# Two-layer graph network on one core: exponentials beside halves of V, one product for sums and counts, transposes in the q banks

### What is the reference?

```python
# N = 6250 nodes, 512 features, 8 heads of 64, fp32
h = jnp.maximum(_layernorm(x, axis=-1), 0.0)
Q = (h @ Wq).reshape(N, H, d); K = (h @ Wk).reshape(N, H, d); V = (h @ Wv).reshape(N, H, d)
score = jnp.einsum('ehd,ehd->eh', K[src], Q[dst]) * scale
score = jnp.exp(jnp.clip(score, -5.0, 5.0))[..., None]
msg = V[src] * score
wV = jax.ops.segment_sum(msg, dst, num_segments=N)
Z = jax.ops.segment_sum(score, dst, num_segments=N)
h = h + (wV / (Z + 1e-06)).reshape(N, D)
# then batch norm over the nodes; x = x + that
```

### Which lines change?

A row of `kv_d` is now a half of K, a half of V, the other half of K, the other half of V. The exponentials are written over the last four columns of each half of K, beside the half of V, as fp32. One product of 260 columns for each group and half (four a step) adds both counts and sums into an accumulator `acc`, of which there are two of two banks; the separate product for the counts, the split of the exponentials into two parts and their buffers are gone. The transposed one-hots go into the q bank that their own step will use next, so the transpose of step s waits for the product with q of step s - 2. The start of a window clears its two banks with 260 columns each and no longer waits for the clip of the following step.

```diff
--- before.py
+++ after.py
@@ -47,11 +36,14 @@
     TCH = -(-(STEPS + U) // P)
     TS = TCH * P
     TAIL = (GROUPS + 1) * GE - E
+    HALF = D // 2
+    HH = HEADS // 2
+    ACC = HH + HALF
     OUTSIDE = 1 << 14
     PAIRS = WINDOWS // 2
     NB = 4
     FOURS = WINDOWS // NB
-    assert WINDOWS * WIDTH < 1 << 15 and N <= OUTSIDE and WINDOWS == 2 * PAIRS + 1 == NB * FOURS + 1 and TS <= 512 and GROUPS <= 512 and D == 512
+    assert WINDOWS * WIDTH < 1 << 15 and N <= OUTSIDE and WINDOWS == 2 * PAIRS + 1 == NB * FOURS + 1 and TS <= 512 and GROUPS <= 512 and D == 512 and ACC <= 512
 
     src_pad = nc.dram_tensor("src_pad", (GROUPS + 1, GE), I32).ap()
     dst_pad = nc.dram_tensor("dst_pad", (GROUPS + 1, GE), I32).ap()
@@ -268,9 +260,9 @@
                 nb = sb(ctx, "nb", [P, 2])
                 hT_hi = sb(ctx, "hT_hi", [P, 2, D], F32R)
                 hT_lo = sb(ctx, "hT_lo", [P, 2, D], F32R)
-                o_sb = sb(ctx, "o_sb", [P, 2, 2, D])
+                o_sb = sb(ctx, "o_sb", [P, 2, 4, HALF])
                 w_b = sb(ctx, "w_b", [P, KC, D])
-                w_st = (o_sb[:, :, :, :].rearrange("p a b d -> p (a b) d"), w_b)
+                w_st = (o_sb[:, :, :, :].rearrange("p a (k b) d -> p (a k) (b d)", b=2), w_b)
                 norm2 = x1[:, 0, :].bitcast(I32)
                 grow = h[:, :, :].bitcast(I32)
                 slots = sums[:, :].bitcast(F16)
@@ -404,7 +396,7 @@
                             dve.wait_ge(made, M * w + 2)
                             if later(w):
                                 dve.wait_ge(stored[par], 16 * i)
-                            nc.vector.tensor_copy(o_sb[:, par, 0, :], ps_o[par][1][:, :])
+                            nc.vector.tensor_copy(o_sb[:, par, 0:4:2, :], ps_o[par][1][:, :].rearrange("p (b d) -> p b d", b=2))
                             dve.wait_ge(q_high, w + 1)
                             nc.vector.tensor_tensor(q_part(w, 1), ps_o[par][0][:, :], q_part(w, 0), ALU.subtract).then_inc(by_dve, 1)
 
@@ -463,7 +455,7 @@
                             if later(w):
                                 act.wait_ge(stored[par], 16 * i)
                             nc.scalar.copy(q_part(w, 0), ps_o[par][0][:, :]).then_inc(q_high, 1)
-                            nc.scalar.copy(o_sb[:, par, 1, :], ps_o[par][2][:, :]).then_inc(by_act, 1)
+                            nc.scalar.copy(o_sb[:, par, 1:4:2, :], ps_o[par][2][:, :].rearrange("p (b d) -> p b d", b=2)).then_inc(by_act, 1)
 
                         norm(0, 0, 0)
                         norm(1, 0, 1)
@@ -1014,22 +1006,28 @@
             AHEAD = 4
             with ExitStack() as ctx:
                 kv = sb(ctx, "kv", [P, U, G, 2 * D])
-                hot = sb(ctx, "hot1", [P, U, G, P], F32R)
+                hot = sb(ctx, "hot1", [P, U, G, P])
                 hotT = sb(ctx, "hotT", [P, 2, G * P], F16)
                 score = sb(ctx, "score", [P, U, G * HEADS])
-                wgt = sb(ctx, "wgt", [P, U, G * HEADS])
-                parts = sb(ctx, "parts", [P, 4, G, 2, HEADS], F32R)
                 ps_q = [pb(ctx, f"ps_q{k}", [P, G * D]) for k in range(2)]
-                ps_h = pb(ctx, "ps_h", [P, 512])
-                pss = pb(ctx, "psa", [P, 2 * D])
-                psc = pb(ctx, "psw", [P, 512])
+                acc = pb(ctx, "acc", [P, 4 * D])
                 rows_in = sems("rows_in1_", U)
                 hot_made, turned, copied, expanded, multiplied = (
                     sem("hot_made1"), sem("hot_turned"), sem("hot_copied"), sem("expanded"), sem("multiplied"))
                 reduced, clipped, weighed, by_act, by_dve = (
                     sem("reduced"), sem("clipped"), sem("weighed"), sem("scaled_by_act"), sem("scaled_by_dve"))
-                ps_made, high = sem("ps_made1"), sem("weights_high")
+                ps_made = sem("ps_made1")
                 slots = sums[:, :].bitcast(F16)
+
+                def blocks(u):
+
+                    return kv[:, u, :, :].rearrange("p g (a c) -> p (g a) c", a=2)
+
+                def keys(u):
+                    return blocks(u)[:, :, 0:HALF]
+
+                def weights(u):
+                    return blocks(u)[:, :, HALF - HH:HALF]
 
                 def steps(i, u, delta):
 
@@ -1071,18 +1069,17 @@
                         def copy_hot(s, i, u):
                             act.wait_ge(turned, s + 1)
                             act.wait_ge(expanded, AHEAD + s - 1)
-                            nc.scalar.copy(hotT[:, u % 2, :], ps_h[:, 0:G * P]).then_inc(copied, 1)
+                            nc.scalar.copy(hotT[:, u % 2, :], ps_q[u % 2][:, 0:G * P]).then_inc(copied, 1)
 
                         def weigh(s, i, u):
                             act.wait_ge(clipped, s + 1)
-                            nc.scalar.activation(wgt[:, u, :], score[:, u, :], ACT.Exp).then_inc(weighed, 1)
+                            nc.scalar.activation(weights(u), score[:, u, :].rearrange("p (b h) -> p b h", h=HH), ACT.Exp).then_inc(weighed, 1)
                             act.wait_ge(weighed, s + 1)
-                            act.wait_ge(ps_made, s + U - 3)
-                            nc.scalar.copy(parts[:, u % 4, :, 0, :], wgt[:, u, :].rearrange("p (g h) -> p g h", g=G)).then_inc(high, 1)
                             for g in range(G):
                                 for h in range(HA):
-                                    v = kv[:, u, g, D + h * DH:D + (h + 1) * DH]
-                                    last = nc.scalar.mul(v, v, wgt[:, u, g * HEADS + h:g * HEADS + h + 1])
+                                    b = 2 * g + h // HH
+                                    v = blocks(u)[:, b, HALF + h % HH * DH:HALF + (h % HH + 1) * DH]
+                                    last = nc.scalar.mul(v, v, weights(u)[:, b, h % HH:h % HH + 1])
                             last.then_inc(by_act, 1)
 
                         def at(i, u):
@@ -1106,22 +1103,19 @@
                         def multiply(s, i, u):
                             dve.wait_ge(rows_in[u], 16 * G * (i + 1))
                             dve.wait_ge(expanded, AHEAD + s + 1)
-                            k = kv[:, u, :, 0:D]
-                            nc.vector.tensor_tensor(k, k, ps_q[u % 2][:, :].rearrange("p (g d) -> p g d", g=G), ALU.mult).then_inc(multiplied, 1)
+                            nc.vector.tensor_tensor(keys(u), keys(u), ps_q[u % 2][:, :].rearrange("p (b c) -> p b c", c=HALF),
+                                                    ALU.mult).then_inc(multiplied, 1)
 
                         def scale(s, i, u):
                             dve.wait_ge(weighed, s + 1)
-                            v = kv[:, u, :, D + HA * DH:2 * D].rearrange("p g (h d) -> p g h d", d=DH)
-                            w = wgt[:, u, :].rearrange("p (g h) -> p g h", g=G)[:, :, HA:HEADS]
-                            nc.vector.tensor_tensor(v, v, w.unsqueeze(3).to_broadcast([P, G, HEADS - HA, DH]), ALU.mult)
-                            dve.wait_ge(high, s + 1)
-                            nc.vector.tensor_tensor(parts[:, u % 4, :, 1, :], wgt[:, u, :].rearrange("p (g h) -> p g h", g=G),
-                                                    parts[:, u % 4, :, 0, :].bitcast(F32), ALU.subtract).then_inc(by_dve, 1)
+                            v = kv[:, u, :, 2 * D - (HEADS - HA) * DH:2 * D].rearrange("p g (h d) -> p g h d", d=DH)
+                            w = kv[:, u, :, D + HALF - (HEADS - HA):D + HALF]
+                            nc.vector.tensor_tensor(v, v, w.unsqueeze(3).to_broadcast([P, G, HEADS - HA, DH]), ALU.mult).then_inc(by_dve, 1)
 
                         def reduce(s, i, u):
                             dve.wait_ge(multiplied, s + 3)
-                            nc.vector.tensor_reduce(score[:, u, :].rearrange("p (g h) -> p g h", g=G),
-                                                    kv[:, u, :, 0:D].rearrange("p g (h d) -> p g h d", h=HEADS),
+                            nc.vector.tensor_reduce(score[:, u, :].rearrange("p (b h) -> p b h", h=HH),
+                                                    keys(u).rearrange("p b (h d) -> p b h d", d=DH),
                                                     AX, ALU.add).then_inc(reduced, 1)
 
                         def clip(s, i, u):
@@ -1129,9 +1123,9 @@
                             nc.vector.tensor_scalar(score[:, u, :], score[:, u, :], -5.0, 5.0, ALU.max, ALU.min).then_inc(clipped, 1)
 
                         def flush(at, par):
-                            nc.vector.tensor_reduce(sums[:, ds(at + D, HEADS)], psc[:, 0:2 * HEADS].rearrange("p (t h) -> p h t", t=2),
-                                                    AX, ALU.add)
-                            nc.vector.tensor_copy(sums[:, ds(at, D)], pss[:, ds(par, D)])
+                            ended = acc[:, ds(par * 2, 2 * D)].rearrange("p (a c) -> p a c", a=2)
+                            nc.vector.tensor_copy(sums[:, ds(at + D, HEADS)].rearrange("p (a h) -> p a h", a=2), ended[:, :, 0:HH])
```

(22 more changed lines are left out.)

### What does the profiler show before the change?

One profiled execution on the slowest core, in us unless ns is written; L12 is line 12 of the kernel. 1 busy time (PEld: TensorE's weight loads), 2 busy tenths in 40 slices (PEclk: granted clock), 3 DMA queues, 4 the chain that ended last, 5 costly groups with the idle time before them and its releaser, 6 DMA issues. The chain is left out here.

```text
span 3545.7 us, 59651 instructions
## 1 busy us (share of the span) xinstructions
PE 2925.5 (83%) x11648; PEld 1495.4 (42%) x11649; DVE 2381.9 (67%) x4592; ACT 1625.2 (46%) x6212; POOL 1870.1 (53%) x1929
## 2 busy tenths in 40 slices
PE   4987777767777774999999999999999999999860
PEld 2442222222222221788874444444444444444410
DVE  4643333333333334555548999999999999999976
ACT  2530000000000001222228999999999999999830
POOL 1017777777777772111116555555555555555376
PEclk9997777787777776999999999999999999999985
DMA  2447777777777773344439898898988888898648
GB/s 88 146 143 207 207 207 207 207 208 207 208 208 208 207 207 120 135 149 149 148 132 334 311 312 307 311 314 309 310 310 309 310 307 311 311 310 309 232 139 284
DMA packets 263475, 828.03 MB, mean 234 GB/s; under 512 B 35237, under 2 KB 35239, under 8 KB 263402
## 3 DMA queue, kind: packets, MB, share of 16 engines
q0 software_dynamic: 197504, 693.22, 60.3%
q1 hardware_dynamic: 58910, 121.60, 10.2%
q10 hardware_dynamic: 7020, 12.80, 0.9%
HBM read 750.45 MB, written 77.83 MB: 234 GB/s over the span
## 5 line engine op out<-in xcount | busy, mean ns | idle before, releaser
L1064 POOL DMA_INDIRECT kv<-kv_d,src_t x880 | 827.7, 941 | 677.3 <-PE psw L1204 509.9
L822 POOL DMA_INDIRECT rows<-y_d,src_t x880 | 844.5, 960 | 485.1 <-issue 246.4
L1085 ACT ACTIVATE kv<-kv,wgt 128x64 f32<-128x64 f32 x4400 | 1096.9, 334 | 0.0
L1201 PE MATMUL psa<-kv,hot 128*128 128x512 f32 x1760 | 863.6, 613 | 29.1 <-ACT kv L1085 27.9
L909 PE MATMUL pss<-rows,hot 128*128 128x512 f16 x1760 | 564.0, 452 | 270.8 <-DMA rows<-y_d,src_t 248.2
L1110 DVE TENSOR_TENSOR kv<-kv,ps_q 128x1024 f32<-128x1024 f32 x440 | 533.0, 1211 | 35.5 <-PE ps_q L1185 20.0
L1123 DVE TENSOR_REDUCE score<-kv 128x16 f32<-128x1024 f32 x440 | 531.2, 1207 | 0.0
L1007 ACT ACTIVATE var<-var 128x512 f32<-128x512 f32 x2 | 1.3, 629 | 1136.6 <-DVE var L994 1136.6
L1201 PEld LDWEIGHTS psa<-kv,hot 128*128 128x128 f32 x1760 | 303.9, 190 | 395.6 <-issue 386.2
L1185 PE MATMUL ps_q<-sums,hotT 128*128 x1760 | 453.9, 381 | 0.0
L843 DVE TENSOR_SCALAR rd<-psc 128x1 f32 (+1 forms) x49 | 7.7, 158 | 545.7 <-PE psc L911 545.7
(11 more groups left out here) (186 smaller groups left out, 3401.7 us busy)
## 6 DMA issues: line engine op xcount, KB each, us to landing
kv_d<-o_sb SPq DMA_DIRECT2D x49, 512.0 KB, 2.8
rows<-y_d,src_t POOLq DMA_INDIRECT x880, 3.7
kv<-kv_d,src_t POOLq DMA_INDIRECT x880, 5.3
y_d<-y SPq DMA_DIRECT2D x49, 256.0 KB, 2.0
x_d<-x_sb SPq DMA_DIRECT2D x49, 256.0 KB, 3.3
h_d<-h SPq DMA_DIRECT2D x49, 256.0 KB, 3.4
h1b<-h_d SPq DMA_DIRECT2D x49, 256.0 KB, 2.9
x1b<-x_d SPq DMA_DIRECT2D x49, 256.0 KB, 4.4
```

Source lines behind the costliest of these rows:

```text
L822: pool.indirect_dma_start(rows[:, u, g, :], None, y_d[0:N, :], bass.IndirectOffsetOnAxis(src_t[:, m:m + 1], 0)).then_inc(rows_in[u], 16)
L1064: pool.indirect_dma_start(kv[:, u, g, :], None, kv_d[0:N, :], bass.IndirectOffsetOnAxis(src_t[:, m:m + 1], 0)).then_inc(rows_in[u], 16)
L1085: last = nc.scalar.mul(v, v, wgt[:, u, g * HEADS + h:g * HEADS + h + 1])
L1201: nc.tensor.matmul(pss[:, ds(par, D)], hot[:, u, g, :].bitcast(F32), kv[:, u, g, D:2 * D], start=False, stop=(g == G - 1), skip_group_chec ...
```

### How fast was the old version?

| | before |
|---|---|
| median of 3 runs | 3548.2 us |
| lowest, highest | 3547.92, 3549.33 us |
| span of the profiled execution | 3545.7 us |
| PE busy | 2925.5 us (83%) |
| VectorE (DVE) busy | 2381.9 us (67%) |
| ScalarE (ACT) busy | 1625.2 us (46%) |
| GpSimd (POOL) busy | 1870.1 us (53%) |
| attention loop | about 1870 to 3360 us |

### What did the forecast say?

The prediction took VectorE to bound the attention loop at 3.38 us a step. From 3548 us it took 35 for the subtraction and 10 for the count-bank wait, giving 3503 us, range 3480 to 3550.

### What happened to the run time?

About level: a run takes 0.25% more time than it did.

| | before | after |
|---|---|---|
| median | 3547.3 us | 3555.8 us |
| lowest, highest | 3544.7, 3549.3 | 3551.6, 3557.3 |
| ratio after to before | | 1.0025, 95% interval 1.0016 to 1.0033 |
| span of the profiled execution | 3545.7 us | 3551.6 us |

The kernel is slower, by 8.5 us. The forecast had it 45 us faster, at 3503 us.

A forecast was written before the change was run, and what follows sets the result against it.

The forecast's parts named there:

- Pace: Attention loop: VectorE sets the pace at 3.38 us a step, with TensorE 0.4 us under it.
- The subtraction of low parts: VectorE, attention loop: taking this operation off saves about 0.08 us a step, about 35 us over 440 steps.
- Two accumulators: Each window's first group: TensorE's wait for a single count bank goes, saving some 10 us over the stage.
- Short passes: TensorE's sums: eight passes of 260 columns at about 0.22 us make 1.75 us, against 1.71 for four of 512.
- The new wait: Chain of q product, transposes, expansion and handovers in the attention loop: 2.75 us, still under the step.
- strongest slower case: TensorE's sums: loads and passes overlap less, 0.32 us for each of eight, 3.6 us a step, about 3640 us; slower 0.16.
- 0.4 us of slack a step: TensorE in the attention loop: a step lasts 2.99 us unhindered, 0.4 us under the pace.

### Why was the prediction wrong?

The forecast was 3503 us; the kernel took 3555.8 us. The main cause is that the new wait for the q product (VectorE's product of K and q) stands in TensorE's own instruction stream, ahead of that engine's register loads and branch: it closes a loop over TensorE's sequencer of 3.30 us a step, where VectorE alone needs 3.14. With nothing but three register loads moved ahead of that wait the kernel took 3493.3 us.

**Pace.** The prediction had VectorE set the pace. This held for the kernel before, and the saving on it was real. The subtraction of low parts took 0.08 us a step (start to start); the usual shortest step fell from 3.22 to 3.14 us, as forecast, 37 us over 440 steps. It was forecast at 35.

**Two accumulators.** Forecast at 10 us, which was sized too small: VectorE's wait ahead of its product, 18.4 us in 1000, is 27 us over the loop's 1490, and TensorE's share of it, 12.2 us in 1000, is 18. With the register loads moved, that share was gone from the trace. The kernel then took 54.6 us less than the kernel before: 37 for the subtraction leave 18. With one accumulator instead of two, and the turned one-hots in a bank of their own, it took 3517.2 us.

**Short passes.** The fear that eight passes of 260 columns would fill TensorE did not come true. From the first of the eight to the transposes behind them it took 1.85 us, about 0.22 us a pass with a 0.19 us weight load hidden behind each, and with all of them in place the kernel ran at 3493.3 us.

**The new wait: the step that failed.** The prediction counted it as a chain of data only: q product 1.21 us, transposes 0.3, expansion (TensorE's product that gives each edge its q) 1.03, handovers 0.2, together 2.75 us, less than a step. It leaves out ScalarE's copy of the transposed one-hots (0.35 us), but this chain has two steps' time and does not bind. What was left out at a price is who waits. The wait for the q product is in TensorE's own stream, ahead of the transposes, and everything behind it in that stream waits too: the column's register load, the expansion, two register loads and a branch for the next sums. In the kernel before this was done while the sums ran, since the product waited for there had ended a step earlier. Now it starts only when this step's product ends, and 2.24 us pass until the next sums' first weight load. Then come 2.08 us of sums and transposes, 1.07 of expansion until the product after next can start, and 1.22 of product:

2.24 + 2.08 + 1.07 + 1.22 = 6.61 us for two steps, 3.30 a step.

The trace has products at 2614.33 and 2620.93 us, 6.60 apart, where VectorE alone could do two steps in 6.28. Window starts and the loop's own branch come on top, so the measured step is 3.40 us. Moving the three loads of 0.29 us ahead of the wait, with no dependency or matrix work changed, took 62 us off (3555.8 to 3493.3 us). That is more than the 54.6 us that the rest of the change gains, so the kernel came out 8 us slower. Two other runs bear it out without this difference. The same move of loads in the kernel before, which lacks the new wait, changed nothing (3547.6 against 3547.9 us). And the turned one-hots in the q banks with the new wait, put into the kernel before without short passes, made it 52 us slower (3600.0 us), with the same 2.24 us from the q product's end to the next sums.

The prediction had its strongest slower case in the passes and not in this wait, because it costed TensorE by its matrix work, whose rows showed 0.4 us of slack a step. The sequencer's work is not counted as busy, so that slack did not show that it needed its lead.

It matters little how the wait is written. In the changed kernel the wait for the q product stands alone in the sequencer. With the two waits ahead of the transposes in the other order, it went with the transposes' weight load; this gave back 17 of the 62 us, and 13 of the 52 us without short passes.

The Trainium skill, "Perfetto Trace Analysis", section "Sequencer-only Instruction", says that such an instruction's wait is spent in the sequencer and isn't in the profile, which has only the execution. The trace agrees: the wait has a record of 0.05 us, starting 0.04 us after the product's end in every step. Its section "Tensor Engine Instruction" says that an engine instruction goes with its wait into a wait queue and the sequencer is then ready for the next. The measurement differs, and it decides: with the wait on the transposes' weight load the next register load still came 0.15 us after the product's end, in all 587 steps looked at of the two kernels with the waits in the other order. Instructions that only waited for the array did not hold the sequencer so: in the changed kernel, where the wait was met before the transposes were issued, the register work went on before the transposes started in 290 of 294 steps. Whether the register operation itself, the second weight load or the number queued makes the unmet wait hold it was not tried.

### What carries over to other kernels?

When a change moves a wait to a later event, ask what else stands behind it in the same engine's stream: register loads, branches and waits take sequencer time that no busy share shows, and they are hidden only while the sequencer is ahead. Put table loads and address work ahead of the late wait; here that turned a loss of 8 us into a gain of 55. Where a wait's named releaser had long been done, look at the engine's own sequencer records before looking for a dependency.

### What did the runs show of the hardware?

- A register load of one value took 0.29 us on TensorE's sequencer and some 0.44 us from one to the next with its arithmetic; a compare and branch took 0.21 us. Three loads and a branch are about 1.5 us of a 3.4 us step.
- Passes of 260 columns in fp32 with a weight load of 0.19 us each ran 0.22 us apart, at a granted clock of 1.00 (2.4 GHz): the loads stayed hidden.
- An unmet wait on a weight load of the transposes held back the register work behind it as a wait of its own did (0.15 against 0.265 us from the product's end to the next load). An unmet wait for ScalarE on the first weight load of the sums did the same (0.07 us from the end of ScalarE's work to the register operation, in 266 of 301 steps).
